# Causal attention of 16 heads and 4 batches: head loop unrolled, four query tiles side by side in the output product, output projection inside the attention stage

**Trace summary.** How to read it: one execution, slowest core, us unless ns; L and a number is a source line. 1 busy time by engine, 2 the same in 40 slices (tenths; PEclk the granted TensorE clock), 3 DMA queues, 4 the chain that set the end, 5 groups by cost and what they waited for, 6 DMA issues and landing times. The chain is left out here.

```text
span 4319.3 us, 100563 instructions
## 1 busy us (share of the span) xinstructions
PE 4047.8 (94%) x34894; PEld 2712.2 (63%) x34894; DVE 2917.3 (68%) x7670; ACT 1720.6 (40%) x3152; POOL 1014.3 (23%) x1498
## 2 busy tenths in 40 slices
PE   7999999999999994999999999999999999999996
PEld 3555555555555553767766767677677677676676
DVE  3444443444444433988988988898898898898891
ACT  2222222222222211555555555555555555555551
POOL 1333333333333331211211211121121121121110
PEclk9999999999999997999999999999999999999998
DMA  2110110100100003211010010101101101001015
GB/s 91 33 33 29 35 35 29 34 29 29 34 29 29 25 25 101 78 46 36 28 45 31 34 38 31 47 25 36 46 22 43 39 22 47 34 29 43 31 36 163
DMA packets 105778, 178.34 MB, mean 41 GB/s; under 512 B 7674, under 2 KB 84986, under 8 KB 103162
## 3 DMA queue, kind: packets, MB, share of 16 engines
q1 hardware_dynamic: 101226, 166.78, 11.8%
q10 hardware_dynamic: 4144, 5.91, 0.4%
HBM read 122.18 MB, written 52.05 MB: 40 GB/s over the span
## 5 line engine op out<-in xcount | busy, mean ns | idle before, releaser
L695 ACT ACTIVATE probs<-ps_attn 128x512 f32<-128x512 f32 (+1 forms) x2304 | 1274.1, 574 | 1203.7 <-PE ps_attn L817 1190.7
L817 PE MATMUL ps_attn<-ident,rows 128*128 128x128 f32 x8704 | 1343.0, 284 | 90.1 <-issue 77.4
L817 PEld LDWEIGHTS ps_attn<-ident,rows 128*128 128x128 f32 x8704 | 998.0, 144 | 447.4 <-issue 199.8
L763 DVE CUSTOM_DVE_ANT_0 rows<-ps_attn,factor 128x1024 f32<-128x1024 f32 (+7 forms) x1029 | 1014.4, 986 | 88.1 <-issue 69.0
L673 POOL TENSOR_TENSOR rows<-rows,hide 128x128 f32<-128x128 f32 x1024 | 468.7, 458 | 2052.1 <-DVE rows L741 2049.7
L803 PE MATMUL ps_attn<-kx,qx 128*128 128x512 bf16 (+3 forms) x2574 | 737.0, 353 | 104.9 <-DVE row_max L763 69.3
L741 DVE TENSOR_SCALAR rows<-rows,row_max 128x256 f32<-128x256 f32 (+15 forms) x1028 | 816.6, 794 | 0.0
L834 PE MATMUL ps_attn<-probs,vx 128*32 128x128 f32 x17408 | 619.8, 276 | 0.2
L369 DVE TENSOR_TENSOR act<-ps,silu_w 128x512 f32<-128x512 f32 x256 | 175.1, 688 | 642.5 <-POOL silu_w L185 642.5
L185 POOL TENSOR_TENSOR silu_w<-silu,weightT 128x512 f32<-128x512 f32 x256 | 338.6, 1323 | 1076.5 <-ACT silu L254 1075.6
L834 PEld LDWEIGHTS ps_attn<-probs,vx 128*32 128x32 f32 x17408 | 465.6, 109 | 133.5 <-ACT probs L695 70.7
(11 more groups left out here) (104 smaller groups left out, 2782.7 us busy)
## 6 DMA issues: line engine op xcount, KB each, us to landing
qx<-q_parts SPq DMA_DIRECT2D x68, 384.0 KB
kx<-k_parts SPq DMA_DIRECT2D x136, 192.0 KB
factor_next<-table SPq DMA_DIRECT2D x17, 1024.0 KB, 19.0
q_parts<-parts SPq DMA_DIRECT2D x96, 128.0 KB
k_parts<-parts SPq DMA_DIRECT2D x96, 128.0 KB
qx<-q_parts SPq DMA_DIRECT2D x68, 128.0 KB
kx<-k_parts SPq DMA_DIRECT2D x68, 128.0 KB
x_sb<-x SPq DMA_DIRECT2D x16, 512.0 KB, 3.4
```

What stands on the lines that cost most here:

```text
L695: nc.scalar.activation(probs[c % NPROB][:, 0:m * P], ps[:, 4 + c % 2, 0:m * P], ACT.Exp, scale=SM_SCALE).then_inc(probs_done, 1)
L763: nc.vector.tensor_tensor_reduce(out=rows[n % NROW][:, k0:k0 + kn], in0=ps[:, 2 * (c % 2):2 * (c % 2) + 2, :].rearrange("p a b -> p (a b)" ...
L817: last = nc.tensor.transpose(ps[:, 4 + c % 2, i * P:(i + 1) * P], rows[n % NROW][:, k * P:(k + 1) * P], ident[:])
```

**Old kernel.**

| what | value |
|---|---|
| time, median of 3 runs (lowest, highest) | 4319.68 us (4319.68, 4319.75) |
| the profiled execution: its own time, its span | 4321.09 us, 4319.3 us |
| mean granted TensorE clock | 0.976 |
| TensorE matmuls busy | 4047.8 us, 94% |
| VectorE busy | 2917.3 us, 68% |
| ScalarE busy | 1720.6 us, 40% |
| GpSimd busy | 1014.3 us, 23% |
| feed-forward block, attention block, output projection (from, to) | about 0 to 1654, 1654 to 4215, 4215 to 4319 us |
| busy from 2110 to 4100 us (1990 us): TensorE, VectorE, ScalarE | 1861.3, 1748.6, 1049.7 us |

**Task.**

```python
q, k, val = proj(Wq), proj(Wk), proj(Wv)                     # b h n 16
R = abs(pos[:, None] - pos[None, :])
R_hat = (1 + exp(v)) / (1 + exp(v - w * R))                  # per head
scores = relu(einsum('bhqd,bhkd->bhqk', q, k)) * R_hat
scores = where(causal, -inf, scores)
attn = softmax(scores / sqrt(16))
ctx = einsum('bhqk,bhkd->bhqd', attn, val)                   # -> b n 256
out = x + (ctx @ Wo + bo) + ffn(xn)     # ffn: two of 8 experts, with low-rank additions
```

**Modification.**

- The loop over the heads becomes straight code over 64 units (batch by batch, head by head). q, k, v and the factor are double-buffered by unit; the factor is loaded for each unit from DRAM and no longer copied by VectorE.
- A chunk is one key block of four query tiles (a quad, in the order of quads 3, 0, 2, 1). The four column tiles are the four query tiles. The accumulator is one PSUM bank, a column range per quad; it is copied to SBUF and transposed once per unit, and there is no fold product and no zero product.
- Transposes, folds and the projection share a ring of three PSUM banks; before, transposes had two. Scores run up to 76 key blocks ahead. The scores that belong to a chunk are issued right behind its transposes.
- GpSimd hides keys with affine_select in place of an addition; the one-column memset ahead of each scaling is gone.
- The output projection of a batch is issued in the stream of the next batch; that of the last batch stands behind the last unit. The decay table is made in a block ahead of the feed-forward part.

```diff
...
+QUAD = 4
+NQ = QT // QUAD
...
+NU = B * H
+NTB = 3
+NPROB = 8
...
+        factor = [sb(f"factor{i}", [P, N]) for i in range(2)]
+        qx = [sb(f"qx{i}", [P, N], BF16) for i in range(2)]
+        kx = [sb(f"kx{i}", [P, N], BF16) for i in range(2)]
...
+        rows = [sb(f"rows{i}", [P, QUAD, (i + 1) * QUAD * P]) for i in range(NQ)]
...
+        order = [q for i in range(NQ // 2) for q in (NQ - 1 - i, i)]
+        tiles, slots, chunks = [], [], []
+        for u in range(NU):
+            for q in order:
+                for r in range(QUAD):
+                    t = QUAD * q + r
+                    slots += [(len(tiles), k, min(SLOT, (t + 1) * P - k)) for k in range(0, (t + 1) * P, SLOT)]
+                    tiles.append((u, q, r))
+                t0 = QUAD * q
+                blocks = [[(k, r) for r in range(QUAD) if k <= t0 + r] for k in range(t0 + QUAD)]
+                chunks += [(u, q, b) for b in blocks[:-2] + [blocks[-2] + blocks[-1]]]
...
+        def row_free(s):
+            n, k0, kn = slots[s]
+            u, q, r = tiles[n]
+            return chunk_at[u - 1, q, (k0 + kn) // P - 1] if u else -1
...
+        BATCH, LAG_P, LAG_E, LAG_F = 4, 2, 1, 4
+        LEAD = 76
...
+            while made < NS and key_blocks[made] <= t_blocks + LEAD and row_free(made - 2) < c:
+                slots_after[c].append(made)
...
+        ring, read_count = [], {}
+        for c in range(NC):
+            ring.append(("chunk", c))
+            if c < NC - 1:
+                ring += [("fold", u) for u in fold_after.get(c, ())]
+                ring += [("ctx", k) for k in ctx_after.get(c, ())]
+                ring += [("proj", k) for k in proj_after.get(c, ())]
...
+            for u in range(2, NU):
+                load_qk(u)
+                load_factor(u)
+                b, i = u // H - 1, u % H
+                if b >= 0 and i >= 5 and (i - 5) % 3 == 0:
+                    g = (i - 5) // 3
+                    store(b, g)
+                    n = b * GB + g + 2
+                    load_y(n // GB, n % GB)
...
+                diag = rows[q][:, r, t * P:(t + 1) * P]
+                pool.wait_ge(row_done, n + 1)
+                nc.gpsimd.affine_select(out=diag, in_=diag, compare_op=ALU.is_ge, fill=MASKED, base=0,
+                                        pattern=[[-1, P]], channel_multiplier=1).then_inc(diag_done, 1)
...
+            def scale(s):
+                n, k0, kn = slots[s]
+                u, q, r = tiles[n]
+                if s == first_slot[u]:
+                    dve.wait_ge(factor_in[u % 2], 16 * (u // 2 + 1))
+                if row_free(s) > freed[s]:
+                    dve.wait_ge(t_psum, ring_at["chunk", row_free(s)] + 1)
+                if k0:
+                    dve.wait_ge(scaled, s)
+                dve.wait_ge(s_psum, s + 1)
...
+            def score(s, i):
+                n, k0, kn = slots[s]
+                u, q, r = tiles[n]
+                t, k = QUAD * q + r, k0 + i * G
+                wd = min(G, kn - i * G)
+                if i == 0:
+                    if s == first_slot[u]:
+                        pe.wait_ge(qk_in[u % 2], 16 * LOADS * (u // 2 + 1))
+                    if s >= 2:
+                        pe.wait_ge(scaled, s - 1)
+                ins = mm(ps[:, 2 * (s % 2) + i, 0:wd], qx[u % 2][:, t * P:(t + 1) * P], kx[u % 2][:, k:k + wd], start=True, stop=True)
+                if (i + 1) * G >= kn:
+                    ins.then_inc(s_psum, 1)
+
+            def transposed(c):
+                u, q, blocks = chunks[c]
+                n = tile_at[u, q, QUAD - 1]
+                if blocks[0][0] == 0:
+                    pe.wait_ge(row_done, n + 1)
+                if blocks[-1][0] >= QUAD * q:
+                    pe.wait_ge(diag_done, n + 1)
+                wait_for_bank(pe, "chunk", c)
+                pieces = [(s, i) for s in slots_after[c] for i in range((slots[s][2] + G - 1) // G)]
+                bank = bank_of("chunk", c)
+                for i, (k, r) in enumerate(blocks):
+                    last = nc.tensor.transpose(bank[:, i * P:(i + 1) * P], rows[q][:, r, k * P:(k + 1) * P], ident[:])
+                    if i + 1 == len(blocks):
+                        last.then_inc(t_psum, 1)
+                for s, i in pieces:
+                    score(s, i)
+
+            def output(c):
+                u, q, blocks = chunks[c]
+                if blocks[0][0] == 0:
+                    if c == first_chunk[u]:
+                        pe.wait_ge(vx_done, u + 1)
+                if c == min(batch_after[output_at[c]]) and evacs_before[output_at[c]]:
+                    pe.wait_ge(o_done, evacs_before[output_at[c]])
+                pe.wait_ge(t_read, read_count["chunk", c])
+                for i, (k, r) in enumerate(blocks):
+                    last = mm(ps[r * QW:(r + 1) * QW, ACC, q * P:(q + 1) * P], vx[u % 2][:, k, :], probs[c % NPROB][:, i * P:(i + 1) * P],
+                              start=(k == 0), stop=(k == QUAD * q + r))
+                last.then_inc(pv_done, 1)
...
+            def folded(u):
+                pe.wait_ge(o_done, 2 * u + 2)
+                wait_for_bank(pe, "fold", u)
+                for q in range(NQ):
+                    last = nc.tensor.transpose(bank_of("fold", u)[:, q * P:(q + 1) * P], o_parts[u % 2][:, q, :], ident[:])
+                last.then_inc(t_psum, 1)
...
+            def ctx_transposed(b, g, d):
+                pe.wait_ge(normed, H * (b + 1))
+                wait_for_bank(pe, "ctx", (b, g, d))
+                for i in range(GT):
+                    last = nc.tensor.transpose(bank_of("ctx", (b, g, d))[:, i * P:(i + 1) * P], v_ctx[b % 2][:, g * GT + i, d * P:(d + 1) * P], ident[:])
+                last.then_inc(t_psum, 1)
...
+            def project(b, g, half):
+                n = b * GB + g
+                if n == 0:
+                    pe.wait_ge(wo_in, 16)
+                pe.wait_ge(t_read, read_count["ctx", (b, g, DT - 1)])
+                wait_for_bank(pe, "proj", (b, g, half))
+                for i in range(2):
+                    for d in range(DT):
+                        last = mm(bank_of("proj", (b, g, half))[:, i * D:(i + 1) * D], ctxT[n % 2][:, d, (2 * half + i) * P:(2 * half + i + 1) * P], wo_sb[:, d, :],
+                                  start=(d == 0), stop=(d == DT - 1))
+                last.then_inc(t_psum, 1)
...
+            for c in range(NC):
+                transposed(c)
+                for k in batch_after.get(c, ()):
+                    output(k)
+                if c == NC - 1:
+                    break
+                for u in fold_after.get(c, ()):
+                    folded(u)
+                for k in ctx_after.get(c, ()):
+                    ctx_transposed(*k)
+                for k in proj_after.get(c, ()):
+                    project(*k)
...
-        output_projection(nc, wo, y_dram, v_all, ident, out)
+        decay_table(nc, table, w, v)
...
+        attention(nc, q_parts, k_parts, v_dram, y_dram, table, wo, ident, out)
```

More of the change, by code:

```diff
@@ L493, in attention, with decay_table @@
+def decay_table(nc, table, w, v):
     ctx = ExitStack()
@@ L501, in attention @@
         DC = N // P
[L502 to L507, removed]
-        w_neg, v_bc, ev1 = sb("w_neg", [P, H]), sb("v_bc", [P, H]), sb("ev1", [P, H])
[L509 to L523, removed]
@@ L530, in attention @@
[L530 to L551, removed]
@@ L552, in attention @@
[L552 to L568, removed]
@@ L573, in attention @@
[L573 to L591, removed]
+        zero = sb("zero", [H, P - 1])
+        w_neg, v_bc, ev1 = sb("w_neg", [P, H]), sb("v_bc", [P, H]), sb("ev1", [P, H])
+        factors = sb("factors", [P, H, DC])
+        dist = sb("dist", [P, DC])
+        wv_in, wv_done, ev_done, dist_done, zero_done = (sem(n) for n in ("wv_in", "wv_done", "ev_done", "dist_done", "zero_done"))
@@ L598, in _ @@
             sp.dma_start(v_bc[:], v.rearrange("(a n) -> a n", a=1).to_broadcast([P, H])).then_inc(wv_in, 16)
[L600 to L610, removed]
@@ L612, in _ @@
-            load_qk(0, 0)
-            sp.wait_ge(factor_step, 3)
[L614 to L636, removed]
@@ L637, in _ @@
-            for j in range(B):
-                sp.wait_ge(qk_in[j], 16 * LOADS * (H + 1))
-            sp.wait_ge(factor_in, 16 * (H + 1))
+            sp.wait_ge(zero_done, 1)
+            sp.dma_start(table[:, 0:P - 1], zero[:]).then_inc(table_stored, 16)
+            sp.wait_ge(factor_step, 3)
+            sp.dma_start(table[:, P - 1:TABLE].rearrange("h (p c) -> p h c", p=P), factors[:]).then_inc(table_stored, 16)
+            sp.wait_ge(table_stored, 32)
         @block.gpsimd
         def _(pool):
-            nc.gpsimd.iota(dist, pattern=[[1, DC]], base=0, channel_multiplier=DC, allow_small_or_imprecise_dtypes=True).then_inc(dist_done, 1)
+            nc.gpsimd.iota(dist[:], pattern=[[1, DC]], base=0, channel_multiplier=DC, allow_small_or_imprecise_dtypes=True).then_inc(dist_done, 1)
@@ L644, in _ @@
```

(180 more changed lines are left out.)

361 lines of the change are left out of this document (284 added, 77 removed).

**Effect.** Run time went down by 5.1%.

| what | before | after |
|---|---|---|
| time, median (lowest to highest) | 4319.72 us (4319.68 to 4319.90, 4 runs) | 4097.56 us (4097.37 to 4098.36, 4 runs) |
| ratio, 95% interval | | 0.9486 (0.9470 to 0.9502) |
| span of the profiled execution | 4319.3 us | 4095.7 us |
| mean granted TensorE clock | 0.976 | 0.993 |
| TensorE matmuls, VectorE, ScalarE busy | 4047.8, 2917.3, 1720.6 us | 3916.2, 2800.9, 1690.9 us |

A forecast was written before the change was run, and what follows sets the result against it. TensorE was taken to bound attention, VectorE second near 88%. Loop 105, folds 97 and projection 20 us summed to 222 us off 4319.7, 4098 us; predicted 4100 us, range 4035 to 4185.

The forecast's parts named there:

- the third PSUM bank: Attention's transposes: a third bank for them may give a little; no time was put on it in the sum.
- The loop: Attention's head loop: 15 turns, each costing TensorE about 7 us, go when it is unrolled, 105 us less.
- The fold: Attention on TensorE: 128 four-product folds of 1.03 us, 132 us, become 64 folds of four transposes, 35 us: 97 us less.
- The projection: Output projection behind attention, 109 us: 59 us move into the stream, about 30 us stay behind, 20 us less.
- The start: Ahead of attention: decay table made first, some 20 us, no 34.5 us wait, but four long rows to fill; taken as zero.
- The other side: Each of 64 attention units opens with about 4 us waiting for loads or VectorE, 250 us, ending at 4350; slower given 0.04.
- what only lightens VectorE: Attention stage: TensorE bounds it and VectorE stands second, near 88%, so lightening VectorE alone takes nothing off the time.

**Why the prediction was right, and why its sum was not.**

The forecast was 4100 us, 222 less than before: 105 for the head loop written out, 97 for folds and 20 for the projection moved into attention. Measured were 4097.6 against 4319.7 us. That the number came out is luck. Two terms were too big, and one that had been waved off, the third PSUM bank for transposes, was the biggest of all.

**The main cause** of the 222 us is that the attention stage runs 142 us shorter, and the most of that hangs on the third PSUM bank (TensorE's results go into eight such banks, and an engine reads them from there). The changed kernel with two banks in the ring (the banks that transposes, folds and projection fill in turn) takes 4219.7 us, 122 more, 120.5 of them in the attention stage. TensorE transposes a chunk into a bank, ScalarE reads it with the exponent (574 ns in the mean), and only then may TensorE fill the bank again; with two banks TensorE stood ahead of transposes for 165.8 us in 1000 (59.8 of it put down to the exponents), with three for 43.2. With two banks but exponents of half the columns (372 ns) the kernel took 4153.6 us: 66 of the 122 us came back with nothing but ScalarE's time shortened. The same cut in the old kernel with its loop written out gave 56 us (4252.1 to 4196.5), so ScalarE's time stood in TensorE's line there too; that it did so through the two banks is read from the waits in the code and was not tried with a third. There was no room for a third before: four banks held scores, two transposes and two the output sums with the folds. The changed kernel needs one bank for the output sums, and that is what frees one. By the Trainium skill, "Perfetto Trace Analysis", section "Matmuls", independent groups should rotate through PSUM banks so that the evacuation of one overlaps the products of the next; the trace agrees, and here two banks reached that only in part.

**The step that failed** is the sentence that this bank "may give a little". The trace before shows no TensorE matmul waiting for ScalarE's exponents, but its weight loads did, 131.9 us over attention, and stood 199.5 us more ahead of transposes under "issue" (time for which the profile shows nothing that was waited for), the stops at the turns among it. The forecast read the waits of the matmuls only. The waits of the weight loads (us in total, times, longest us), before:

```profile
PEld ps_attn L817 <- issue: 199.5, 613, 6.2
PEld ps_attn L817 <- ACT probs L695: 131.9, 456, 0.5
```

and after:

```profile
PEld ps_attn L877 <- issue: 90.0, 452, 0.4
...
PEld ps_attn L877 <- ACT probs L741: 0.4, 2, 0.2
```

**The loop** was put at 15 turns of 7 us, 105 us. Written out alone it gave 71 us (4323.0 to 4252.1). The stop itself was read rightly: from the last fold of a head to the next transposes 6.35 us became 0.94. But a head became shorter by 4.2 to 4.7 us only, and the rest came back inside the head. Which wait takes it back is not shown. TensorE's waits ahead of transposes for VectorE's rows rose from 1.4 to 36.3 us in 1000, those for the exponents fell from 53.2 to 6.7; yet halved exponents gave 56 us there, and VectorE's memsets taken away 3 us, which relieved VectorE by 10 us only. By the Trainium skill, "Runtime: NRT & Kernel Launch", section "Instruction fetch mechanics", a taken branch beyond the pages at hand forces a fetch before execution goes on; the stop at each turn, 5.2 us in the mean, without anything in the profile that it waits for, and its absence in straight code agree with it.

**The fold**, the product that adds two partial sums, was put at 128 times 1.03 us, less 35 us for what replaces it, 97 us. 1.03 us is the time in which its matmuls were busy, with a modelled end; the next instruction started after 0.83 us. Three of its four products left out gave 54 us, where 99 were expected. In the company of a ring of two banks nothing of it can be seen: the changed kernel with two banks stands 32 us below the old one with its loop written out, and the projection's move accounts for 37 us by an estimate from the kernel with three banks (83 us less behind the last fold, 2 us more ahead of the first transpose, 44 us more in the stream). The folds, ScalarE's copies and the additions of the projection share the ring with the transposes. With two banks the waits of the transposes for GpSimd's masks, for the copies of the folds and for the projection's additions and copies were together 40.3 us in 1000 (19.8 + 9.3 + 9.3 + 1.9), with three 5.4.

**The projection** was put at 20 us less. Behind the last fold the time fell from 108.1 to 25.3 us, 83 where 79 were forecast; the part in the stream was put at 59 us and costs about 44 (without it the kernel took 4053.2 us). So the term is nearer to 39 us.

**The start** was taken as zero, and is +1.6 us: the decay table ahead of everything costs 15.3 us, the shorter way to the first transpose gives 13.7 back.

**The other side**, a wait of 4 us at each of 64 units for loads or for VectorE, did not come: the longest wait of TensorE for VectorE in attention is 2.0 us, and no wait for a load stands there after the first unit, though DMA traffic rose from a mean of 41 to 54 GB/s and a factor needs 19.2 us to land. The forecast also had it that what only lightens VectorE leaves the time as it is. That is not wholly so: with the one-column memsets put back VectorE was busy for 24 us more and the kernel took 11.7 us more.

So the chain as measured: 71 us from the straight code, some 32 from everything else but the third bank (the projection's 37 among it), 122 from the bank, 225 in all against the 222 (the kernel before read 4323.0 us beside these runs and 4319.7 beside the changed kernel). These are prices in this order; they are not additive in another. That the total of the stage came out (143 us forecast for attention, 142 measured) is luck, the bank's 122 us in the place of what the loop and the folds did not give. Why the fold gave nothing with the ring of two was not tried apart, nor what the other 56 us of the bank's price are, which the shorter exponents did not bring back. With them the transposes still waited 20.1 us in 1000 for the exponents, and 26.9 for the folds' and the projection's use of the same two banks, which the transposes of the kernel before did not share.

**What to carry to other kernels.**

When two engines hand PSUM banks back and forth, look at the idle time of the weight loads as well as that of the matmuls, and price one bank more: here two banks or three made 122 us of 4220, and a smaller accumulator was what left room for the third. Read an instruction group's cost on TensorE from the start of one to the start of the next, not from its busy time (0.83 us in place of 1.03 for a fold). A stop that is removed need not give back its length: 7 us a turn were counted, 4.7 came. Before an instruction's summed durations are taken for its cost, look whether it runs beside another: the memsets summed to 91 us and added 24 to VectorE's busy time.

**What the runs showed of the hardware that was not expected.**

The turn of a loop with a body of some 156 us costs TensorE 5.2 us of standing still in the mean (4.3 to 6.1), and then more, as its clock falls in the stop. Stretches of the kernel before around a turn (start and end us, length; busy us and count of TensorE matmuls, weight loads, VectorE, ScalarE, GpSimd; granted clock, DMA share, GB/s):

```profile
1855.00:1860.00 5.00, 4.23 (x67) 3.06 (x57) 3.80 (x12) 1.58 (x3) 1.70 (x4) 1.00 0.38 131
1860.50:1865.00 4.50, 0.00 (x0) 0.00 (x0) 0.47 (x4) 0.00 (x0) 0.00 (x0) 0.54 0.46 155
1865.30:1868.00 2.70, 2.70 (x11) 2.17 (x12) 0.00 (x0) 1.19 (x2) 0.00 (x0) 0.50 0.15 58
1868.00:1871.00 3.00, 3.00 (x16) 2.60 (x15) 2.77 (x6) 1.20 (x2) 0.34 (x1) 0.50 0.13 52
1871.00:1874.00 3.00, 3.00 (x46) 2.25 (x45) 2.80 (x10) 1.54 (x3) 0.57 (x2) 0.98 0.12 49
```

The granted clock is 1.00, then 0.54 in the stop, 0.50 (the 1.2 GHz level) until 1871 us, and back at 0.98 behind it; eight transposes take 1.96 us in place of 1.04 to 1.09. In the changed kernel it is 1.00 through attention from 1720 us on.

VectorE's one-column memset, 59 ns, starts inside the scaling that it stands ahead of (at 2021.43 us beside a scaling of 0.55 us that starts at 2021.41 us, in the old kernel with its loop written out). 1536 of them put back made VectorE busy for 24 us more, not for 91.
